# Later pooled products, an earlier maximum, and three output stores for four, at the end of a fused residual block

## What was changed

The pooled products of step 0 all stand behind the last score; two pieces of them stood ahead of `attend(2)` and of `score(2)`. On VectorE the last maxima come ahead of step 1's transpose. ScalarE does the last exponentials ahead of the first copy of pooled results. SyncE sends groups 0 to 3 in one store and 4 and 5 in another, for three stores of two groups each.

```diff
@@ block.sync
-            for g in (0, 2, 4):
-                store(sp, g, g + 2)
-            sp.wait_ge(s["d_out"], 16 * 4)
+            store(sp, 0, 4)
+            store(sp, 4, STEP_2)
+            sp.wait_ge(s["d_out"], 16 * 3)
@@ block.scalar
             exp(1)
             tanh(2)
             copy_x3n(1)
+            exp(2)
             copy_pooled(0)
-            exp(2)
             copy_pooled(2)
             copy_pooled(4)
             store(act, STEP_2, G)
@@ block.vector
             denominators(1)
             copy_last_x3n()
+            below_scores(2)
             turn(1)
-            below_scores(2)
             turn(2)
             denominators(2)
             finish(6, 7)
@@ block.tensor
             turn_x3(1)
             mask(2)
-            pooled(0, 0, 1)
             attend(2)
             turn_x3(2)
-            pooled(0, 1, 2)
             score(2)
-            pooled(0, 2, 4)
+            pooled(0, 0, 4)
             pooled(1, 0, 2)
             pooled(2, 0, 2)
```

## The program it belongs to

```python
    x = x + _L0_cond_ref(x, condB_zX[:, None], condB_zY[:, None], condB_zR[:, None], 1, 1)
    x = x + _L1_cond_ref(x, itok_B_0_7, L1_cond_weight, L1_cond_bias)
    x = x + _L2_cond_ref(x, itok_B_0_7, L2_cond_wi, L2_cond_wo, ...)
    x = x + _L3_cond_ref(x, L3_cond_W1, L3_cond_b1, L3_cond_v, itok_B_0_2)
...
        attn_in = jnp.tanh(jnp.einsum('bsd,da->bsa', hidden, W1) + b1)
        scores = jnp.einsum('bsa,a->bs', attn_in, v)
...
        masked_scores = jnp.where(mask, scores[:, None, :], NEG_INF)
        p = jax.nn.softmax(masked_scores, axis=-1)
        cnt = jnp.sum(mask, axis=-1).astype(hidden.dtype)
        pooled = jnp.einsum('bjl,bld->bjd', p, hidden) / cnt[..., None]
        return pooled
```

## Where the time went without the edit

| | before |
|---|---|
| median of 3 runs | 52.15 us (52.02 to 52.48) |
| the profiled execution, its own time | 52.76 us |
| its span in the trace | 51.0 us |
| TensorE (PE) busy | 45.7 us, 90% |
| VectorE (DVE) busy | 32.6 us, 64% |
| ScalarE (ACT) busy | 22.4 us, 44% |
| stores by SyncE's queue (SPq) | 3, of 128 KB each, median 2.9 us to landing |
| store by ScalarE's queue (ACTq) | 1, of 128 KB, 2.2 us to landing |
| chain that ended last | PE 58%, DVE 11%, DMA 9%, ACT 6% |

### Its profile

The page is one execution under the profiler, slowest core; times in us unless marked ns, Lnnn a source line. Parts: engine busy times, 40 slices in busy tenths (PEclk is TensorE's granted clock), DMA queues, the critical chain, the costliest instruction groups (busy, mean ns, idle before and its releaser), DMA issues.

```text
span 51.0 us, 1102 instructions
## 1 busy us (share of the span) xinstructions
PE 45.7 (90%) x356; PEld 35.0 (69%) x356; DVE 32.6 (64%) x83; ACT 22.4 (44%) x72; POOL 16.9 (33%) x31
## 2 busy tenths in 40 slices
PE   4999699999999999996999999999999999999400
PEld 4998424577978686856783675768899989766200
DVE  2248958699498999999314994573854361654700
ACT  0900255897883999200404004284592020557200
POOL 5129149956908108706983000000003300040000
PEclk9999999999999999999999999999999999999996
DMA  0598999930000000000000000000000000000532
GB/s 0 117 198 265 369 304 345 381 127 10 0 0 13 0 0 0 0 0 6 6 0 0 0 0 0 0 0 13 0 0 0 0 0 0 0 0 35 178 121 92
DMA packets 2054, 3.28 MB, mean 64 GB/s; under 512 B 240, under 2 KB 1392, under 8 KB 2048
## 3 DMA queue, kind: packets, MB, share of 16 engines
q1 hardware_dynamic: 1760, 2.99, 18.5%
q10 hardware_dynamic: 288, 0.22, 1.3%
HBM read 2.69 MB, written 0.52 MB: 63 GB/s over the span
## 4 chain that ended last, share of the span: by engine, by line
PE 58%; DVE 11%; DMA 9%; ACT 6%; issue 4%; SPq 2%; ACTq 1%; DVEq 1%
PE bank L693 10%; PE bank L701 9%; DMA x_sb<-x_next 9%; PE bank L694 9%; PE bank L727 5%; PE bank L745 4%; PE bank L830 3%; PE bank L765 3%; ACT hh L346 3%; PE bank L855 2%; PE bank L876 2%; DVE sums L457 2%; PE bank L896 2%; ACT wb L323 2%; PE bank L844 2%
## 5 line engine op out<-in xcount | busy, mean ns | idle before, releaser
L516 DVE SCALAR_TENSOR_TENSOR hl<-bank,hh 128x512 fp32r<-128x512 f32 x8 | 5.3, 687 | 2.2 <-ACT hh L346 2.2
L265 POOL TENSOR_TENSOR part<-e,rden 128x128 f32<-128x128 f32 (+1 forms) x2 | 0.7, 348 | 16.7 <-DVE rden L574 16.7
L323 ACT COPY wb<-wsub 128x128 f32 x26 | 5.9, 299 | 0.0
L346 ACT ACTIVATE hh<-bank 128x512 fp32r<-128x512 f32 x8 | 4.4, 593 | 2.9 <-PE bank L701 2.8
L706 PE MATMUL bank<-const-float32-0.0 128*128 128x128 f32 x16 | 4.0, 429 | 0.8 <-PEq L1051 0.8
L693 PE MATMUL bank<-hh,woh 128*128 128x256 f32 (+1 forms) x12 | 4.4, 368 | 0.0
L706 PEld LDWEIGHTS bank<-const-float32-0.0 128*128 128x128 f32 x16 | 3.7, 331 | 0.9 <-issue 0.7
L693 PE MATMUL bank<-hh,a2h 128*128 128x256 f32 (+1 forms) x12 | 4.2, 350 | 0.0
L701 PE MATMUL bank<-hl,a2h 128*128 128x256 f32 (+1 forms) x12 | 3.9, 328 | 0.0
L701 PE MATMUL bank<-hl,woh 128*128 128x256 f32 (+1 forms) x12 | 3.8, 320 | 0.0
L694 PE MATMUL bank<-hh,a2l 128*128 128x256 f32 (+1 forms) x12 | 3.8, 320 | 0.0
(11 more groups left out here) (118 smaller groups left out, 116.2 us busy)
## 6 DMA issues: line engine op xcount, KB each, us to landing
wout<-w_out SPq DMA_DIRECT2D x1, 576.0 KB, 6.9
wsub<-w_subject SPq DMA_DIRECT2D x1, 512.0 KB, 4.6
out<-res SPq DMA_DIRECT2D x3, 128.0 KB, 2.9
win<-w_in SPq DMA_DIRECT2D x1, 320.0 KB, 4.8
bin_<-b_in SPq DMA_DIRECT2D x1, 256.0 KB, 5.8
late_sb<-late SPq DMA_DIRECT2D x1, 256.0 KB, 5.9
x_sb<-x_next SPq DMA_DIRECT2D x1, 192.0 KB, 4.5
pin<-pool_in SPq DMA_DIRECT2D x1, 146.0 KB, 6.8
```

What stands on the lines that cost most here:

```text
L323: act.copy(wb[:, b], wsub[:, bass.ds(at, D)]).then_inc(s["wb_ready"], 1)
L346: act.activation(hh[:, c, k], PS_HID[K * c + k][:], ACT.Relu).then_inc(s["hh_ready"], 1)
L516: dve.scalar_tensor_tensor(out=hl[:, c, k], in0=PS_HID[K * c + k][:], scalar=0.0, in1=f32(hh[:, c, k]), op0=ALU.max, op1=ALU.subtract).the ...
```

## A guess before measuring

It took the kernel as bound by a three-engine chain for the last two groups, up to store; the score's 0.4 us gain, partly given back, left 0.3 us: 52.15 less 0.3 is 51.8 us, range 51.4 to 52.2.

## On the chip

New time over old: 1.0059, so slower.

| | before | after |
|---|---|---|
| median | 52.30 us (14 runs) | 52.69 us (14 runs) |
| ratio after to before | | 1.0059, 95% interval 1.0031 to 1.0087 |
| the profiled execution, its own time | 52.76 us | 52.75 us |
| its span | 51.0 us | 50.9 us |
| TensorE busy | 45.7 us | 44.5 us |

The change made the kernel slower by 0.6%, about 0.3 us. Two of the 14 runs after, both of 54.4 us, fell in a slower state of the chip and are left out of the ratio. The two profiled executions took the same time, since the one of before was above its median and came 0.29 us later to the last step: its last addition of x3 (L530) began at 44.00 us, the one of after at 43.71 us.

A forecast was written before the change was run, and what follows sets the result against it.

The forecast's parts named there:

- the chain up to the store: Last two groups, from up through tanh, score, maximum and pooled product: ScalarE's store issued near 48.0 for 48.33 us.
- the two pooled pieces: Step 0's pooled products on TensorE, 0.35 us each: moving them behind the last score ends that score 0.4 us earlier.
- 48 passes behind the score: Pooled products of steps 0 and 1 on TensorE: loads take 1.2 us, to 46.8, giving back part of the gain.
- At its 2.2 us to landing the end moves by 0.3 us.: End of kernel: ScalarE's store lands 2.2 us after issue, so its earlier issue ends the kernel 0.3 us sooner.
- I count nothing for either: Stores: possible loss of SyncE's 1587 ns issue stall, and three stores falling closer together, both put at nothing.
- The way to the other side: Store of groups 4 and 5 keeps slow issue, 2.9 us to landing, behind a double-size transfer: lands 50.9 for 50.5.

## Afterwards

### Why the prediction was wrong

**Main cause.** The change made the kernel 0.6% slower (52.69 for 52.30 us). The last result did come 0.22 us earlier, but it doesn't set the end. The end hangs on a 16 KB instruction fetch, which is on one of the 16 DMA engines for 1.14 to 1.24 us while the output is stored, in two ways. First, the issue of SyncE's last store is held until 0.37 to 0.39 us behind the end of the fetch, and this store, not ScalarE's, is the last to land in both kernels. On all engines but one it was done 1.81 us behind the end of the fetch, before and after, and the fetch ended at the same place (4.72 and 4.70 us behind the start of the last addition of x3). So the shorter chain gained nothing. Second, the engine with the fetch has store rows waiting. Before, the first 128 KB store had passed it when the fetch began. With the change the first store is issued 1.0 us later and is twice as large, so the rows of all eight groups, 32 KB on this engine for 24 KB, come behind the fetch. The last landing came 2.12 us behind the end of the fetch for 1.83 us, 0.29 us more. That is of the size of the rows added: 8 of 2 KB and 16 of 1 KB at 84 and 46 ns, for 24 of 1 KB, are 0.30 us, an estimate. This engine was done 0.31 us behind all others, where before all were done within 0.02 us. With the fetch moved ahead of the stores by extra instructions on TensorE, no issue was held, and the same change made the tail, from x3 to the last landing, 0.20 us shorter (6.00 for 6.20 us), in one trace of each. The timed runs of this pair, 53.58 us with the change and 53.68 us without it, are too coarse to confirm it.

**Right: the chain up to the store.** I said that the two pooled pieces cost the chain 0.4 us; the maximum came 0.36 us earlier against x3. I said that part would be given back as TensorE had 48 passes behind the score, and that the last store would be issued 0.3 us earlier; it was 0.22 us.

**Wrong: "At its 2.2 us to landing the end moves by 0.3 us."** This is the step that failed. It took ScalarE's store as the one that ends the kernel, with a fixed time to landing. The 2.2 us were not that store's own: all stores raise one semaphore, and the profile gives the last landing to the store issued last. By queue, ScalarE's rows were over at 49.76 us in both traces, and the rows of SyncE's last store at 50.11. SyncE's last issue began no earlier with the change (3.58 us behind x3 for 3.51) and was held until the fetch was over. With the fetch moved, ScalarE's store did land last in both kernels, 1.9 us behind its issue in both, and only then did the earlier issue bring an earlier end.

**Wrong: the stores "I count nothing for either".** I had read the 1587 ns issue, and allowed that it may go with fewer stores on SyncE. It did not: it took 1509 ns with two stores, 1144 ns with the new orders and three, and when the last store of SyncE was given to ScalarE the long issue, 1189 ns, went with it. It ended 0.37 to 0.39 us behind the end of the fetch in each of the six traces that have the fetch at the end. And the later, larger first store, put at nothing, is the 0.29 us on the engine with the fetch.

The way to the other side that I named, at 52.55 us, had the right store, that of groups 4 and 5 with its slow issue kept, and near the right time: it was to land 0.4 us later, and against x3 the last landing came 0.27 us later. What it had not seen is the fetch. A transfer of double size is not slow by itself: with the fetch moved away the changed tail was the shorter one, and the merged stores alone measured a ratio of 0.9997. The range of 51.4 to 52.2 us missed 52.69 us on that side. Of the miss, 0.15 us is the kernel before, 52.30 us in 14 runs for the 52.15 us of three from which I counted.

The Trainium skill, "Runtime: NRT & Kernel Launch", section "Instruction fetch mechanics", says that each engine's instruction store is refilled in blocks of 16 KiB, 256 instructions, over a DMA queue of its own, and that the cost is "mostly hidden". The trace agrees on the block: one packet of 16,384 bytes. In the trace of before TensorE had begun 182, 432 and 692 of its instructions 0.9 us ahead of the three fetches, 250 and 260 apart, and adding 96 rows to TensorE moved the last fetch by 1.2 us and by 3.6 us against x3. With the added rows the counts 0.9 us ahead of the fetches were 285 and 204 apart with the change, and 315 and 134 without it. That the fetches are TensorE's is thus likely, but no view names their owner, and the count doesn't tell when they come. On the cost this case differs: by way of the stores, the fetch at the end costs 0.35 us before the change and 0.8 us after it (tails of 6.55 for 6.20 us with the fetch moved, and of 6.82 for 6.00, from one trace each).

The Trainium skill, "DMA: Bandwidth & Descriptors", section "Queues, rings and completion order", says that each DMA engine goes from one queue to the next at packet borders, where a packet holds some 9 to 17 descriptors; the packets that the profile counts here are smaller, one row each. By that page no other queue's row can cut into the fetch. The trace of after agrees: the fetch is one record of 1136 ns, and of the first store's 16 small packets 15 came from 48.33 to 48.49 us and the last, of the engine with the fetch, at 49.41.

What stays open: how the 0.3 us divides between the merged stores (ratio 0.9997, 0.9953 to 1.0041) and the new orders (1.0022, 0.9975 to 1.0070), each of which puts the first store behind the fetch; and why an issue is held at all.

### What to carry to other kernels

- The chain of waits ends at the last instruction that computes. Where stores follow, look at the last landing too, at the longest issue among them, and in the DMA view for a packet that isn't the kernel's: the end can hang on one engine of 16 with a fetch on it.
- Where several stores raise one semaphore, a landing that the profile gives for one of them goes by the order of issue. Look by queue at whose rows are last: here it was SyncE's store, and not the one issued last.
- Early small stores have a worth that no chain shows: what is through before such a fetch doesn't wait behind it. Here a first store issued 1.0 us later put 0.29 us on the end, and a chain shorter by 0.22 us took nothing off it.
- Compare tails from an event that both kernels have ahead of the change; a fetch that moves or varies by 0.3 us (0.95 to 1.24 us) is as large as the effect looked for.

### What the runs showed of the hardware

- An instruction fetch of 16 KB took 0.95 to 1.24 us on one DMA engine near the end of the kernels. In six traces an issue begun during it, on a queue with an earlier store's rows not yet moved, ended 0.37 to 0.39 us behind the end of the fetch, on SyncE's queue and on ScalarE's alike; the first store of an idle queue took 0.35 to 0.36 us. The ten loads that SyncE issues in a row at the start took 0.38 to 0.58 us to issue in the trace of before.
- A row of 1 KB took 46 ns on a DMA engine and one of 2 KB 84 ns (medians of the stores).
- Instructions that do next to nothing on TensorE aren't free: a pass of 32x32 weights and 32 columns took 57 ns at the start of the kernel (52 in 2.94 us).
